# V of the cross-attention projected in the Mamba stage, its chunks moved by ScalarE's queue, and a step's last two scores ahead of the product with V

**Profile.** One profiled execution on the slowest core, in us unless ns is written; L12 is line 12 of the kernel. 1 busy time (PEld: TensorE's weight loads), 2 busy tenths in 40 slices (PEclk: granted clock), 3 DMA queues, 4 the chain that ended last, 5 costly groups with the idle time before them and its releaser, 6 DMA issues. The chain is left out here.

```text
span 1181.5 us, 19123 instructions
## 1 busy us (share of the span) xinstructions
PE 965.3 (82%) x5792; PEld 665.2 (56%) x5793; DVE 770.5 (65%) x1632; ACT 542.3 (46%) x1402; POOL 524.2 (44%) x337
## 2 busy tenths in 40 slices
PE   6676768787886877769999999898863999999987
PEld 2332334343433433436666666666643999999975
DVE  4498989897999788348887878688753222222215
ACT  3457434753575354236565656465430322222222
POOL 0668877889789998100000000044043333333420
PEclk9599888988988988969998989799765999999998
DMA  3800362243206401367666557467616111111115
GB/s 103 286 16 2 112 219 91 64 179 134 84 14 222 122 0 56 127 205 217 212 190 213 193 174 235 145 194 222 234 30 212 32 36 36 36 36 36 36 33 166
DMA packets 96404, 146.20 MB, mean 124 GB/s; under 512 B 28952, under 2 KB 85676, under 8 KB 94172
## 3 DMA queue, kind: packets, MB, share of 16 engines
q1 hardware_dynamic: 87276, 133.45, 35.0%
q0 software_dynamic: 3584, 7.51, 1.9%
q10 hardware_dynamic: 5488, 4.57, 1.2%
HBM read 94.81 MB, written 50.69 MB: 123 GB/s over the span
## 5 line engine op out<-in xcount | busy, mean ns | idle before, releaser
L1105 PE MATMUL y_ps<-hb,ident 128*128 128x400 f32 x512 | 223.7, 574 | 109.4 <-POOL hb L729 99.0
L721 POOL TENSOR_TENSOR hb<-w,Bs 128x1600 f32<-128x1600 f32 x64 | 229.9, 3594 | 42.7 <-DVE w L1001 38.5
L1105 PEld LDWEIGHTS y_ps<-hb,ident 128*128 128x128 f32 x512 | 102.6, 213 | 219.6 <-POOL hb L729 136.2
L847 ACT ACTIVATE dA<-w,decay 128x400 f32<-128x400 f32 x256 | 141.9, 587 | 156.9 <-DVE hb L977 107.7
L1461 ACT ACTIVATE w<-w,nmx 100x361 f32<-100x361 f32 x256 | 150.7, 590 | 113.3 <-DVE nmx L1550 113.3
L729 POOL TENSOR_TENSOR hb<-hb,Cs 128x800 f32<-128x800 f32 x64 | 127.1, 1985 | 62.2 <-DVE hb L969 62.1
L1537 DVE CUSTOM_DVE_ANT_0 w<-s_ps,early 100x361 f32<-100x361 f32 x256 | 126.2, 530 | 40.0 <-PE s_ps L1692 36.2
L2025 ACT ACTIVATE hT<-hT_ps,b1c 128x128 f32<-128x128 f32 x256 | 69.5, 383 | 175.4 <-PE hT_ps L2168 175.4
L1416 POOL COPY early<-inv 100x256 f32<-100x256 f32 x16 | 6.4, 399 | 297.1 <-DVE inv L1558 297.1
L2168 PEld LDWEIGHTS hT_ps<-xTt,early 128*128 128x128 f32 x1024 | 122.0, 196 | 3.4 <-issue 1.9
L2168 PE MATMUL hT_ps<-xTt,early 128*128 128x128 f32 x1024 | 122.4, 279 | 1.3 <-DVE xTt L2091 1.3
(11 more groups left out here) (282 smaller groups left out, 1382.5 us busy)
## 6 DMA issues: line engine op xcount, KB each, us to landing
k_rows<-k_sb SPq DMA_DIRECT2D x128, 181.0 KB
k<-k_rows SPq DMA_DIRECT2D x16, 1448.0 KB, 6.5
Bs<-bc_rows SPq DMA_DIRECT2D x16, 800.0 KB, 5.4
Cs<-bc_rows SPq DMA_DIRECT2D x16, 800.0 KB, 7.5
w<-in_L_ffn_W SPq DMA_DIRECT2D x16, 512.0 KB
xe<-zeros SPq DMA_DIRECT2D x8, 935.2 KB
q<-q_rows SPq DMA_DIRECT2D x16, 400.0 KB
early<-in_ctxT SPq DMA_DIRECT2D x16, 361.0 KB, 5.3
```

What stands on the lines that cost most here:

```text
L721: pool.tensor_tensor(hb[:, V % HB_RING:V % HB_RING + 2], du[:, q % 2, half(gp)].unsqueeze(1).to_broadcast(shape), Bs[:, n:n + 2].unsqueeze ...
L847: ins = act.activation(dA[V % 2][:, i * QT:(i + 1) * QT], delta[:, q % 2, g], ACT.Exp, scale=decay[:, g, n:n + 1])
L1105: ins = pe.matmul(y_ps[i][:, 0:QT], ident[:], hb[:, V % HB_RING, i], start=False, stop=(n == STATES - 1))
```

**Starting point.**

| what | value |
|---|---|
| median of 3 runs | 1184.49 us (1182.11 to 1189.27) |
| the profiled execution's own time | 1183.48 us |
| span of the profiled execution | 1181.5 us |
| granted clock of TensorE, mean | 0.902 of full speed |
| TensorE matmuls busy | 965.3 us (82%) |
| VectorE busy | 770.5 us (65%) |
| ScalarE busy | 542.3 us (46%) |
| GpSimd busy | 524.2 us (44%) |

**Task.**

```python
# Mamba (d_inner 512, 16 states, conv of 4, low-rank parts in w_in and w_out)
xs, z = split(x @ w_in.T + lora)
xs = silu(conv(xs)); dt, B, C = split(xs @ w_xproj.T); delta = softplus(dt @ w_dt.T + b_dt)
h[t] = exp(delta[t] * A) * h[t-1] + delta[t] * B[t] * xs[t]
y = (sum_n h * C + xs * Dp) * silu(z)
x = layernorm(x + y @ w_out.T + lora)
# cross-attention, 16 heads of 16
qh, kh, vh = split_heads(x @ wq + bq), split_heads(ctx @ wk + bk), split_heads(ctx @ wv + bv)
logits = qh @ kh.T / sqrt(16) + mask * -1e9
x = layernorm(x + (softmax(logits) @ vh) @ wo + bo)
# experts: 8 of 256 -> 1024 -> 256, the two best for each token, with a capacity
...
x = layernorm(x + moe(x))
```

**Patch.**

- V of all 16 sequences is projected in stage A: 48 chunks (three a sequence), as tasks "v" in the slots `V_AT` (11 in each of the first three quads) and `V_AT_LAST` (15 in the last). TensorE multiplies a chunk of the context with wv, ScalarE copies the bank to `v_sb`, and one unit later issues the chunk's store to DRAM (`v_rows`) and the load of the context of the chunk after next, on its own queue. `ctx_in` and `v_sb` have two buffers each. The first chunk waits for x, wv, wq and bq.
- In stage B, SyncE's queue loads V of the next sequence from `v_rows` into `v_in`, and GpSimd adds bv and pads it into `v`. `values` and `copy_v` of TensorE and VectorE are gone, and stage B's `misc` banks have other turns.
- In each step of stage B the scores of heads 2 and 3 are issued before the product with V and no longer behind it.
- `zeros` moves into a shared tile, so the clearing of rows is waited for at the end of stage A; some semaphores are merged.

```diff
+KEYS = 361
+KCH = [(0, 128), (128, 128), (256, KEYS - 256)]
+V_AT = (2, 9, 11, 14, 25, 26, 27, 28, 29, 30, 31)
+V_AT_LAST = (0, 1, 2, 3, 4, 9, 10, 11, 12, 13, 14, 17, 18, 21, 22)
...
+    chunk = 0
+    for q in range(QUADS):
+        for at in V_AT_LAST if q == QUADS - 1 else V_AT:
+            put(q, at, "v", q, chunk)
+            chunk += 1
+    assert chunk == SEQS * len(KCH)
...
-        zeros = sb("zeros", [P, ROW])
+        zeros = shared.zeros
...
         hb = sb("hb", [P, HB_RING, HALF, QT])
+        wv = sb("wv", [P, DC, D])
+        ctx_in = sb("ctx_in", [P, 2, DC, P])
...
-            sp.dma_start(x1[:], dram["x"].rearrange("s t d -> t s d")).then_inc(x_loaded, 16)
+            sp.dma_start(x1[:], dram["x"].rearrange("s t d -> t s d")).then_inc(wq_loaded, 16)
+            sp.dma_start(wv[:], dram["L0_xattn_wv"].rearrange("(c p) n -> p c n", p=P)).then_inc(wq_loaded, 16)
             load_halved(sp, wq, dram["L0_xattn_wq"], bq, dram["bq"], wq_loaded)
...
+            for i in range(2):
+                sp.wait_ge(v_stored[i], 16 * (SEQS * len(KCH) // 2))
+            sp.wait_ge(cleared, 16 * (EXPERTS + 2))
...
+            def copy_chunk(task):
+                i = task[2]
+                rows = KCH[i % len(KCH)][1]
+                wait_full(act, task)
+                if i >= 2:
+                    act.wait_ge(v_stored[i % 2], 16 * (i // 2))
+                free_bank(act.copy(v_sb[0:rows, i % 2], bank_of(task)[0:rows, 0:D]), task)
+
+            def load_chunk(i):
+                b, (at, rows) = i // len(KCH), KCH[i % len(KCH)]
+                act.dma_start(ctx_in[:, i % 2, :, 0:rows], dram["ctxT"][b].rearrange("(c p) t -> p c t", p=P)[:, :, at:at + rows]
+                              ).then_inc(chunk_loaded[i % 2], 16)
+
+            def store_chunk(task):
+                i = task[2]
+                b, (at, rows) = i // len(KCH), KCH[i % len(KCH)]
+                wait_freed(act, task)
+                act.dma_start(v_rows[b, at:at + rows], v_sb[0:rows, i % 2]).then_inc(v_stored[i % 2], 16)
+                if i + 2 < SEQS * len(KCH):
+                    load_chunk(i + 2)
...
+            for i in range(2):
+                load_chunk(i)
             for V in range(UNITS):
                 q, gp, n = split(V)
                 at = V % (2 * STATES)
                 if V + 2 < UNITS:
                     exps(V + 2)
+                for task in slots.get(divmod(V - 1, 2 * STATES), ()):
+                    if task[0] == "v":
+                        store_chunk(task)
...
+                    if task[0] == "v":
+                        copy_chunk(task)
...
                 if V == 2 * STATES:
-                    dve.wait_ge(wq_loaded, 16 * HALVED)
-                    dve.tensor_scalar(bq[:], bq[:], 0.25, None, ALU.mult).then_inc(q_scaled, 1)
-                    dve.tensor_scalar(wq[:], wq[:], 0.25, None, ALU.mult).then_inc(q_scaled, 1)
+                    dve.wait_ge(wq_loaded, 16 * (HALVED + 2))
+                    dve.tensor_scalar(bq[:], bq[:], 0.25, None, ALU.mult).then_inc(scaled, 1)
+                    dve.tensor_scalar(wq[:], wq[:], 0.25, None, ALU.mult).then_inc(scaled, 1)
...
+                elif name == "v":
+                    i = task[2]
+                    rows = KCH[i % len(KCH)][1]
+                    if i == 0:
+                        pe.wait_ge(wq_loaded, 16 * (HALVED + 2))
+                    pe.wait_ge(chunk_loaded[i % 2], 16 * (i // 2 + 1))
+                    for c in range(DC):
+                        ins = pe.matmul(bank[0:rows, 0:D], ctx_in[:, i % 2, c, 0:rows], wv[:, c],
+                                        start=(c == 0), stop=(c == DC - 1))
...
+        v_in = view(w2[:, W2_EARLY - 1].rearrange("p c d -> p (c d)"), 0, 2, len(KCH), D)
...
-        LEAD = ["K0", "K1", "V0", "V1", "V2", "next K0", "next K1"]
-        FIRST = ["K0", "K1", "V0", "V1", "V2"]
-        ORDER = ["R", "K0", "proj", "K1", "V0", "V1", "V2", "xT", "lg"]
+        LEAD = ["K0", "K1", "next K0", "next K1"]
+        FIRST = ["K0", "K1"]
+        ORDER = ["R", "K0", "proj", "K1", "xT", "lg"]
...
+            def load_v(b, s):
+
+                whole = len(KCH) - 1
+                rows = v_rows[b] if isinstance(b, int) else v_rows[bass.ds(b, 1)].rearrange("a k d -> (a k) d")
+                sp.dma_start(v_in[:, s, 0:whole], rows[0:whole * P].rearrange("(n p) d -> p n d", p=P)
+                             ).then_inc(v_loaded[s], 16)
+                sp.dma_start(v_in[0:KCH[whole][1], s, whole], rows[whole * P:]).then_inc(v_loaded[s], 16)
...
             def lead(seq):
+                load_v(0, 0)
...
                 if seq.makes(2):
-                    sp.wait_ge(misc_full, Seq(seq.it, seq.s - 1).use("V2")[0] + 1)
+                    sp.wait_ge(misc_full, Seq(seq.it, seq.s - 1).use("next K1" if first(seq) else "K1")[0] + 1)
                     load_contexts(sp, dram, shared, ctx_loaded, seq.count(1, 2), s)
                 if seq.makes(1):
                     load_q(seq, 1 - s, seq.count(1, 1))
                     load_k(1 - s, seq.count(STORES, 2 * STORES))
+                    alone(sp)
+                    wait(sp, v_ready, seq.count(len(KCH)))
+                    load_v(seq.count(1, 1), 1 - s)
...
                 if seq.b in W2_AT:
+                    if W2_EARLY - 1 in W2_AT[seq.b]:
+                        sp.wait_ge(v_ready, SEQS * len(KCH))
...
+            def pad_v(seq, s, loaded):
+
+                wait(pool, pv_done, seq.count(SPS))
+                alone(pool)
+                wait(pool, v_loaded[s], loaded)
+                heads = dict(m=PAIRS, i=PAIR // HD)
+                for n, (_, rows) in enumerate(KCH):
+                    pool.tensor_tensor(v[0:rows, s, n, :, 0::2], v_in[0:rows, s, n].rearrange("p (m i r) -> p m i r", **heads),
+                                       bv[0:rows].rearrange("p (m i r) -> p m i r", **heads), ALU.add).then_inc(v_ready, 1)
+
+            def lead(seq):
+                pad_v(seq, 0, V_LOADS)
+
             def body(seq, s):
                 if not first(seq):
                     after(seq)
+                if seq.makes(1):
+                    pad_v(seq, 1 - s, seq.it * V_LOADS + V_LOADS * (s + 1))
...
-            def copy_v(seq, s, n):
-                name, rows = f"V{n}", KCH[n][1]
-                seq.wait_full(dve, name)
-                wait(dve, pv_done, seq.count(SPS))
-                heads = dict(m=PAIRS, i=PAIR // HD)
-                seq.free(dve.tensor_tensor(v[0:rows, s, n, :, 0::2],
-                                           seq.bank(name)[0:rows, 0:D].rearrange("p (m i r) -> p m i r", **heads),
-                                           bv[0:rows].rearrange("p (m i r) -> p m i r", **heads), ALU.add), name)
...
-                copy_v(seq, 0, 1)
-                copy_v(seq, 0, 2)
                 for o in range(DC):
...
-                    if j == 3 and seq.makes(1):
-                        copy_v(seq, 1 - s, 0)
...
-                        if seq.makes(1):
-                            copy_v(seq, 1 - s, 1)
-                            copy_v(seq, 1 - s, 2)
...
-                for n in range(len(KCH)):
-                    values(seq, 0, n)
...
-                Seq(seq.it, seq.s - 1).wait_freed(pe, "V2")
                 for j in range(SPS):
+                    scores(seq, s, j, 2)
+                    scores(seq, s, j, 3)
+                    if j == 2:
+                        pe.wait_ge(v_ready, seq.count(len(KCH), len(KCH)))
                     if j >= 2:
                         times_v(seq, s, j)
                     elif before:
                         times_v(seq, 1 - s, j)
-                    scores(seq, s, j, 2)
-                    scores(seq, s, j, 3)
                     if j or before:
                         for n in range(len(KCH)):
                             turn(seq, j, n)
...
-                    if j == 2 and seq.makes(1):
-                        values(seq, 1 - s, 0)
                     if j == 3:
                         if seq.makes(1):
-                            values(seq, 1 - s, 1)
-                            values(seq, 1 - s, 2)
                             first_scores(seq, 1 - s)
...
+        v_rows = nc.dram_tensor("v_rows", (SEQS, KEYS, D), F32, kind="Internal").ap()
```

More of the change, by code:

```diff
@@ L139, in __init__ @@
         self.bq = view(late, at + G * QT + G * D + DC * D, DC)
+        self.zeros = view(late, at + G * QT + G * D + DC * D + DC, ROW)
         self.last_q_sb = view(late, 2 * 2 * G * QT, 2, DC, QT).bitcast(F32R)
@@ L152, in __init__ @@
         at = [sum(sizes[:i]) for i in range(len(sizes))]
-        self.wk, self.wv = view(early, at[0], DC, D), view(early, at[1], DC, D)
+        self.wk = view(early, at[0], DC, D)
         self.ctxT = view(early, at[2], 2, DC * KEYS).rearrange("p s (c k) -> p s c k", c=DC)
@@ L482, in dispatch, with stage_a @@
         self.send(pool, s)
```

(58 more changed lines are left out.)

**Outcome.** Slower: a run takes 4.2% more time than it did.

The changed kernel takes 1234.5 us (1232.2 to 1239.3, 4 runs) against 1183.3 us (1179.2 to 1189.3, 4 runs) before. The ratio is 1.042, 95% interval 1.038 to 1.046: 51 us slower, where about 35 us faster was forecast. The profiled execution of the changed kernel took 1239.3 us, the slowest of its four, and that of the kernel before 1183.5 us, so the profiles lie 5 us further apart than the medians.

What follows compares the result with a forecast made beforehand. TensorE, busy 91.5 of 100 us in cross-attention, was taken as the nearest limit. From 1184.5 us, 40 for 16 sequences and 2 for the stage's opening came off, 7 for the Mamba stage was added: 1149.5, predicted as 1149 (1131 to 1168).

Steps and rivals of the forecast that it cites:

- 2.5 us off each of 16 sequences: Cross-attention: without V's products and VectorE's padding copies, a sequence goes from 22.9 to 20.4 us, 40 us off in all.
- 22.9 us a sequence: Cross-attention: the starting time of each of 16 sequences, from scores running from 501.1 to 867.2 us.
- the new order as a help: Cross-attention: last two scores ahead of the product with V start VectorE's maxima earlier, keeping new idle time near 2 to 2.5 us.
- GpSimd isn't on the path: Cross-attention: GpSimd takes the padding, and is busy only 5 us of 100 there, so no time was charged.
- 7 us allowed: Mamba stage: cost allowed for 48 added chunks, with 47 us of TensorE, 20 us of ScalarE copies and 96 transfers.
- the risk: Mamba stage: seven units in a row, loads issued about one unit ahead, ScalarE delaying the decays; 7 us allowed.
- the added work of TensorE and ScalarE fits into gaps: Mamba stage: most added work fits, as TensorE is busy 155 of 200 us and ScalarE 117.
- The path to the other side: Mamba stage: ScalarE waits in 48 slots, scans 50 us; softmax loop returns half of 40: 1213 us; slower by over 1%, 0.03.

**Why the prediction was wrong.**

The forecast was 1149 us (1131 to 1168); 1234.5 us were measured, against 1183.3 before.

**The main cause of the outcome: TensorE's clock no longer holds in cross-attention.** The sum took 2.5 us off each of 16 sequences, counting TensorE's work at one and the same clock (its window from 600 to 700 us showed 0.93, and 0.77 after). That is the step that failed. The nine ordinary sequences in the middle of the stage show it. At full clock one of them did get shorter, from 20.7 to 19.2 us, so the mechanism was there, at 1.5 us. But in six of the nine the granted clock fell to its lower level of 1.2 GHz for over half of the sequence, and those took 24.2 us; before, it was for a shorter part of three. With spare matmuls added at three places in each sequence (1.3 us of TensorE at full clock), all nine stayed at 2.4 GHz and took 19.4 us, and the kernel went from 1234.5 to 1207.5 us. The nine together went from 205.0 to 174.2 us, about what the total gained. As 19.4 us is close to the 19.2 us of the changed kernel's one sequence at full clock, what the spare work gave back is the clock. In the Trainium skill, "TensorE: Matmul & The Clock Gate", section "A second HAM failure mode: psum-queue depth-cycling", a bf16 kernel whose TensorE idles for short times between groups of matmuls swings between the two levels and loses throughput by it. The traces here agree on the swings, at 19.2 against 24.2 us a sequence; that short idle times bring them on isn't shown here.

**The size at full clock was off too.** V's products took 2.9 us of TensorE in a sequence before, also at full clock, but without them the sequence is only 1.5 us shorter in the new order of the scores (19.2 us), and 1.1 to 1.5 us in the old one (19.2 to 19.6). The prediction also took 22.9 us a sequence as its start, the mean over the whole stage with its longer first and last sequences; the nine ordinary ones took 21.4.

**Both halves of the change bring on the falls.** The scores' stretch (from the first scores to the last) is 366.1 us before, 382.6 us with V taken out and the old order, 398.0 us with V's products kept and the new order, 397.2 us with both changes. Of nine ordinary sequences three, six, eight and eight fell below a clock of 1.00, two of the last eight only at their end. The prediction counted the new order as a help, since VectorE's row maxima start earlier. ScalarE did wait less for them (35.3 us in 620 to 780 us, 51.4 before), but the order alone made the kernel before 1.8% slower (1208.0 us, interval 1.0 to 2.6%), and putting the old order back in the changed kernel gave 1223.1 us. TensorE's matmuls wait 30.5 us for the maxima ahead of the scores with both changes, 14.1 before, and 11.4 with the old order back: the last two scores need a bank that VectorE has read, and the product with V, which used to stand ahead of them, stands behind. This wait isn't what decides the clock, as it was 18.7 us with the new order alone and eight falls, and 22.1 us with the spare matmuls and none.

**"GpSimd isn't on the path" was wrong at one place.** GpSimd, which pads V now, waits for V's rows ahead of sending expert rows, in order, and once held TensorE up 11.9 us. That sequence took 33.7 us, 12.7 more than its counterpart before. With the padding behind the sending it took 25.0 us, and the scores' stretch was 8.3 us shorter.

**The Mamba stage was mis-sized: 7 us allowed, 27.0 us measured** (18 to 27 us over the profiles of the five kernels with the same Mamba stage). The prediction named the risk, loads issued one unit ahead of their product in seven units in a row, and put too small a price on it. With only the first two context chunks loaded and all products, copies and stores kept, the first scores came at 507.2 instead of 528.1 us, and the total was 13.9 us lower (1220.6 us). The loads land in 5.6 us where they share the DMA engines with B, C and the clearing of rows (2.9 over the whole stage), and TensorE, ScalarE and VectorE's scans wait in turn. Whether the landing or ScalarE's issuing of the loads weighs more wasn't separated. The part of the forecast that the added work of TensorE and ScalarE fits into gaps held: about 6 us are left for it and for the first chunk's wait.

**What the runs give back of the 51 us:** 27 with the spare matmuls, 14 without the loads, and some 5 with the padding moved, which is within the spread of the runs. They were measured one at a time and never together.

**The path to the other side that the prediction named** was ScalarE's waits for the chunks, with VectorE's scans waiting in turn for 50 us, plus half of the gain in cross-attention lost, at 1213 us. The chain of waits came true at about half of that size (27.0 us; VectorE's scans waited 34.4 us for the decays, 9.8 before). In cross-attention the whole gain was lost and 31.1 us more, and the clock wasn't among the rivals.

**What stays open.** Which feature of TensorE's work decides whether the clock holds wasn't separated. It isn't the sum of the work: six spare products in one block (2.6 us a sequence at full clock, twice as much as at the three places) left five of nine sequences with falls and gave 1248.3 us. It isn't the sum of TensorE's idle time in a sequence at full clock, as the profile shows it: that was 1.0 us of 19.4 with the spare matmuls at three places and no fall, 0.9 us of 20.5 with the new order alone and eight falls, and 2.0 us of 20.7 before with three. Nor is it a single short gap: in the changed kernel the same two gaps of 0.64 and 0.46 us stood ahead of a fall at 611.5 us and inside a stretch at full clock at 744 to 748 us. So the place of the spare work or its kind matters, not its amount alone; which of them, and why, stays open. Nor was it tried to add spare work to the kernel before, where three of nine sequences had falls.

**What to carry to other kernels.**

Where a busy TensorE has a granted clock below 1.00, price a change at either level: split the stage into its periods, and read time and clock of each. Taking work off the limiting engine, or reordering it, can cost more by the clock than it saves; spare work at a few places can give that back, and where it helps has to be tried, as the idle times read here didn't tell. A load issued one step ahead on the queue of an engine that works in order must be priced at its landing in the busiest stretch, where it was 5.6 us and not 2.9.

**What the runs showed of the hardware that wasn't expected.**

- The same instructions took 24.41 and 19.15 us in neighbouring sequences of one run, at mean clocks of 0.69 and 1.00.
- Spare matmuls of 1.3 us a sequence at three places made a kernel 27 us faster; 2.6 us a sequence in one block made it 14 us slower.
- At the same clock of 1.00, TensorE's profiled busy time in a sequence fell by 1.5 us (18.68 to 17.17) when 2.9 us of products left it, as the records of two scores lasted 0.86 us instead of 0.41 in four places of a sequence, where it had been one.
- Issuing the scores of two of four heads ahead of the product with V in every step, with nothing else changed, took the clock from 0.93 to 0.76 between 600 and 700 us.
